# Earlier block maxima: VectorE's per-tile x scales move ahead of the gated product of the slot

## The chip, the cores and the metric

One Trainium2 chip, all 8 of its cores. Every core runs the same program on one batch row of the input; no core talks to another. The metric is the device time of one launch in microseconds (us), that of the slowest core. The engines of a core are named as the profile names them: PE (TensorE, matmuls and transposes), PEld (its weight loads), DVE (VectorE), ACT (ScalarE), POOL (GpSimd) and SP (the queue that issues DMAs). Each engine works through its own list of instructions in the order in which the program writes them, and waits at a semaphore where an instruction needs another engine's result.

## The reference

Input y is (8, 2048, 256) in float32. All weights are shared by the eight rows.

```python
q = (y @ Wq + bq) / sqrt(256);  k = y @ Wk + bk;  v = y @ Wv + bv
w = softmax(causal(q @ k.T))
x = layernorm(y + (w @ v) @ Wo + bo)

def fp4_quant_dequant(x):                       # blocks of 16 along the last axis
    scale = max(max(abs(block)) / 6, 1e-12)
    idx = searchsorted([.25, .75, 1.25, 1.75, 2.5, 3.5, 5], abs(block / scale))
    return GRID[idx] * sign(block) * scale

def fp4_linear(x, w):
    return fp4_quant_dequant(x) @ fp4_quant_dequant(w).T

h = silu(fp4_linear(x, w_gate)) * fp4_linear(x, w_up)     # 704 wide
out = layernorm(x + fp4_linear(h, w_down))
```

So each row of x needs, before it goes into the gate and up products, the maximum of the absolute values of its 16 blocks of 16, a size made from it, and the inverse of the size. These three steps are what the change moves.

## The kernel before

The 2048 tokens of a core are 16 tiles of 128. The program is a software pipeline over slots s = 0, 1, 2, ...; in slot s the attention of tile s is started (scores, row maximum, exponential), that of tile s - 1 is finished (product with the values, layer norm), and four older tiles are in the feed-forward part: the gate and up products and the gated product of tile s - 8 (m3 in the code), the quantization of h of tile s - 9 (m4), the down product of tile s - 10 (m5) and the second layer norm of tile s - 11 (m6). From slot 17 on there is no attention work left and another function, step_alone, writes the order. The tile whose gated product falls into slot s is s - 8, so the gated products of slots 8 to 15 are those of tiles 0 to 7.

Products are made in three parts (high by high, high by low, low by high), so PE issues three matmuls, lines 1168, 1169 and 1172, for each. For every operand that PE reads, ACT copies the high part out of PSUM and DVE subtracts it to get the low part (L936 for the probabilities, L941 for the values, L947 for x, L953 for h, L877 for the weights).

The quantization of an x tile m is spread over the engines and over slots. X_SLOT = (6, 8, 9, 10, 11, 11, 12, 12, 13, 13, 14, 14, 15, 15, 16, 17) names the slot in which tile m is quantized:

- DVE, at the end of slot X_SLOT[m] - 1: x_maxima (a reduction, L957, out xamax) and x_inverse (a tensor_scalar with two constants, L1029, out xsize, and a reciprocal, L1032, out xinv). Three instructions per tile.
- POOL in slot X_SLOT[m]: xv_divided (L404), after hv_divided (L453) of the h tile in its own list and ahead of residual (L596).
- ACT: the size (L730) and the scale (L735). DVE: xv_rounded (L410 and L413). POOL: xq_scaled (L419), and behind it root (L620), the power that makes 1/sqrt of the variance.

The order in DVE's list at the end of a slot is: rest_of_h (L953), xv_rounded (L410, L413) for the tiles of this slot, gated_product (L1003, which waits for PE's up product and for ACT's silu), h_maxima (L957 and L1011), h_inverse (L1018), in slots 7 and 8 rest_of_w for the last units of the weights (L877), then x_maxima and x_inverse for the tiles of the next slot. The next slot then begins with residual2 (L968, from slot 11 on), rest_of_v (L941), rest_of_x (L947), rest_of_p (L936) and the score maxima (L1050).

PE's list around the end of a slot is: weighted (the product with the values, psO), turn_h, gate_product, up_product, down_product (17 matmuls on psO), for slots 7 and 8 turn_unit for the units of UNITS_LAST, and then, in the next slot, values(t): six matmuls into score bank 2 that wait for h_done, which is gated_product of the slot before, since that bank held half of the up product. In slots 10 and later with a gated tile, everything else that PE does in the slot stands behind values. turn_p(s, 1) in slot 8 waits for the low part of weight unit 7.

x tiles are centred (centre1 on ACT, which writes nx1, the input of the maxima) in slot m + 2 for tiles 0 to 5 and in slot m + 1 from tile 6 (EARLY) on.

Of the kernel before, what the change touches and what calls it, by code (L numbers as in the profile page):

```python
# [42 lines left out]
EARLY = 6  # L43
# [29 lines left out]
def groups(i):  # L73

    return i // CHUNK + 1
# [5 lines left out]
def program(nc, y, Wq, bq, Wk, bk, Wv, bv, Wo, bo, wg, wu, wd, out):  # L81
    ctx = ExitStack()
    with ctx:
# [202 lines left out]
        def tile_at(s, lag):  # L286

            m = s - LEAD - lag
            return m if 0 <= m <= LAST else None

        def x_at_slot(s):

            return [m for m in range(TILES) if X_SLOT[m] == s]

        def attention_at(s):

            return s if 0 <= s <= LAST else None
# [44 lines left out]
        def after(tile, each=1, more=None):  # L342

            return tile * each + (each if more is None else more)
# [15 lines left out]
        def wait(eng, semaphore, value):  # L360
            if value > 0:
                eng.wait_ge(semaphore, value)
# [33 lines left out]
        def x_at(tile, stage):  # L396
            return x_quant[tile % 2], 4 * (tile // 2) + stage
# [9 lines left out]
        def xv_rounded(eng, m):  # L407
            size = xq[:, m % X_SLOTS, :]
            eng.wait_ge(x_abs, after(m))
            eng.scalar_tensor_tensor(out=xv[:, m % 2, :], in0=size, scalar=1.5 * SPREAD, in1=xv[:, m % 2, :],  # L410
                                     op0=ALU.max, op1=ALU.add).then_inc(x_at(m, 0)[0], 1)
            eng.wait_ge(*x_at(m, 2))
            eng.scalar_tensor_tensor(out=size, in0=size, scalar=1.5 * SPREAD,  # L413
                                     in1=xv[:, m % 2, :], op0=ALU.max, op1=ALU.subtract).then_inc(x_at(m, 0)[0], 1)
# [440 lines left out]
        def _(dve):  # L855
# [75 lines left out]
            def rest_of_p(tile, g):  # L931
                if tile is not None and g < groups(tile):
                    wait(dve, pT_hi_set, after_group(tile, g + 1))
                    slot = after_group(tile, g) % P_SLOTS
                    w = group_width(tile, g)
                    dve.tensor_tensor(pT_lo[:, slot, 0:w], psAB(g)[:, 0:w], pT_hi[:, slot, 0:w].bitcast(F32),  # L936
                                      ALU.subtract).then_inc(pT_lo_set, 1)

            def rest_of_v(t):
                dve.wait_ge(v_hi_set, after(t))  # L940
                dve.tensor_tensor(v_lo[:, t, :], value_bank[:, 0:H], v_hi[:, t, :].bitcast(F32),  # L941
                                  ALU.subtract).then_inc(v_lo_set, 1)

            def rest_of_x(tile):
                dve.wait_ge(xT_hi_set, after(tile))
                hi, lo = x_turned(tile)
                dve.tensor_tensor(lo, x_bank(tile)[:, 0:H], hi.bitcast(F32),  # L947
                                  ALU.subtract).then_inc(xT_lo_set, 1)
# [7 lines left out]
            def block_max(done, src, amax):  # L956
                dve.tensor_reduce(amax, blocks(src), AX.X, ALU.max, apply_absolute_value=True).then_inc(done, 1)  # L957
# [7 lines left out]
            def residual2(tile):  # L965
                wait(dve, c2_set, after(tile - 1))
                dve.wait_ge(down_done, after(tile))
                dve.scalar_tensor_tensor(out=nz2[:, :], in0=nx1[:, tile % N_SLOTS, :], scalar=rstd1(tile),  # L968
                                         in1=down_bank(tile), op0=ALU.mult,
                                         op1=ALU.add if h_by_vector(tile) else ALU.subtract).then_inc(ln2, 1)  # L970
# [49 lines left out]
            def x_maxima(tile):  # L1020
                wait(dve, nx1_set, after(tile))
                block_max(x_scale, nx1[:, tile % N_SLOTS, :], xamax[:, :])

            def x_inverse(tile):
                wait(dve, x_scale, after(tile, 3, 1))
                wait(dve, xscale_set, after(tile - 4))
                if tile >= 4:
                    wait(dve, *x_at(tile - 4, 1))
                dve.tensor_scalar(xsize[:, tile % 4, :], xamax[:, :], SIXTH * NUDGE, 1e-12 * NUDGE,  # L1029
                                  ALU.mult, ALU.max).then_inc(x_scale, 1)  # L1030
                wait(dve, x_scale, after(tile, 3, 2))
                dve.reciprocal(xinv[:, tile % 4, :], xsize[:, tile % 4, :]).then_inc(x_scale, 1)  # L1032

            def maximum(t, prev, m4):

                if groups(t) == 1:
                    wait(dve, scores_done, after_group(t, 1))
                    dve.tensor_reduce(neg_max[:, :], psS[:, 0:(t + 1) * P], AX.X, ALU.max,
                                      negate=True).then_inc(max_merged, 1)
                else:  # L1040
                    for c in range(groups(t)):
                        if c == groups(t) - 1:
                            rest_of_p(prev, 2)
                        dve.wait_ge(scores_done, after_group(t, c + 1))
                        lo, hi = score_cols(t, c)
                        if c == groups(t) - 1 and masked_late(t):
                            dve.tensor_tensor(psS[:, hi - P:hi], psS[:, hi - P:hi], mask[:, :],
                                              ALU.add).then_inc(masked, 1)
                            dve.wait_ge(masked, masks(t + 1))
                        dve.tensor_reduce(chunk_max[:, c:c + 1], psS[:, lo:hi], AX.X, ALU.max).then_inc(max_part, 1)  # L1050
                        if c == 0 and m4 is not None:
                            h_magics(m4)
                    wait(dve, max_part, maxima(t + 1))
                    dve.tensor_reduce(neg_max[:, :], chunk_max[:, 0:groups(t)], AX.X, ALU.max,
                                      negate=True).then_inc(max_merged, 1)
# [9 lines left out]
            def step(s):  # L1065
                t, prev = attention_at(s), attention_at(s - 1)
                m3, m4, m5, m6 = (tile_at(s, lag) for lag in (GATE, H_QUANT, DOWN_AT, LN2))
                if m6 is not None and t is not None:
                    residual2(m6)
                if t is not None:  # L1070
                    rest_of_v(t)
                if m3 is not None:
                    rest_of_x(m3)
                if m6 is not None and t is None:
                    residual2(m6)
                rest_of_p(prev, 0)
                rest_of_p(prev, 1)
                if t is not None:
                    maximum(t, prev, m4)
                else:  # L1080
                    rest_of_p(prev, 2)
                    if m4 is not None:
                        h_magics(m4)
                if m6 is not None:
                    stats2(m6)
                if t is not None:
                    exponent_bias(t)
                    if groups(t) == 1 and m4 is not None:
                        h_magics(m4)
                weights(s)  # L1090
                if m6 is not None:
                    moments2(s, m6)
                rest_of_p(prev, 3)
                if t is not None:
                    for item in chunk_work(t):
                        rest_of_work(*item)
                for n in UNITS_BESIDE.get(s, ()):
                    rest_of_w(n)
                if prev is not None:
                    residual1(prev)  # L1100
                if m5 is not None:
                    rest_of_h(m5, 0)
                if prev is not None:
                    moments1(s, prev)
                if m5 is not None:
                    rest_of_h(m5, 1)
                for m in x_at_slot(s):
                    xv_rounded(dve, m)
                if m3 is not None:
                    gated_product(m3)  # L1110
                m2 = tile_at(s + 1, GATE)
                if m2 is not None and x_turned_ahead(m2):
                    rest_of_x(m2)
                if m3 is not None:
                    h_maxima(m3)
                    h_inverse(m3)
                for n in UNITS_LAST.get(s, ()):
                    rest_of_w(n)
                for m in x_at_slot(s + 1):
                    x_maxima(m)  # L1120
                    x_inverse(m)

            def step_alone(s):
                m3, m4, m5, m6 = (tile_at(s, lag) for lag in (GATE, H_QUANT, DOWN_AT, LN2))
# [408 lines left out]
```

## Time and profile before

| | before |
|---|---|
| time, median of 3 runs | 311.3 us |
| lowest, highest | 311.27, 313.04 us |
| span of the profiled execution, slowest core (core 2) | 308.3 us |
| spans of all cores | 306.4 to 308.3 us |
| PE busy | 273.7 us (89%) |
| PEld busy | 254.6 us (83%) |
| DVE busy | 236.8 us (77%) |
| ACT busy | 165.4 us (54%) |
| POOL busy | 150.1 us (49%) |
| chain that ended last | DVE 40%, PE 39%, issue 7%, ACT 6% |

The span is from the first to the last instruction of the profiled execution; the device time of the runs has some 3.0 us around it (311.3 less 308.3). The profiled execution's own device time is not listed beside its span. "Busy" of PE is modelled from overlapping matmuls and is no measure of how well it is used; where PE waits is read from the gaps between the starts of its instructions. L numbers are lines of the kernel's file.

### The profile page before, as it was taken

To read this page: it belongs to the slowest core of one execution; us is meant where nothing else is said; L and a number is where in the kernel's file an instruction comes from. 1 tells how busy PE (TensorE), PEld (TensorE's weight loads), DVE (VectorE), ACT (ScalarE), POOL (GpSimd) and SP (SyncE) were. 2 spreads that over 40 slices of the span, in tenths; PEclk is the share of its full clock that TensorE was granted. 3 is DMA by queue.
4 is the path that set the end of the run, shared out by engine and by line. 5 is a ranking of instruction groups with operands and counts; after the bars stand their busy time and mean duration, and the time that the engine had idled before them with its cause. 6 is when DMAs were issued, how large, how long until landed. Compare 5 with 4: busy or idle time off the path is not lost.

```text
span 308.3 us, 5165 instructions; the slowest of 8 cores (306.4 to 308.3 us)
## 1 busy us (share of the span) xinstructions
PE 273.7 (89%) x1847; PEld 254.6 (83%) x1847; DVE 236.8 (77%) x515; ACT 165.4 (54%) x352; POOL 150.1 (49%) x150
## 2 busy tenths in 40 slices
PE   2487997998979999999999999999979988999963
PEld 2365985887869887979999898998979988999952
DVE  0567697877795969596887969789693999999893
ACT  1152464754437584936729376483843544656443
POOL 3056496187221756446573546626353645444512
PEclk9989599999999999999999999999999999999999
DMA  5930002000200000000000000000000000000001
GB/s 142 271 140 0 2 0 70 2 0 2 69 0 3 9 2 0 10 2 0 9 3 26 2 4 21 3 26 3 4 21 2 26 19 17 20 18 20 17 34 51
DMA packets 9291, 8.26 MB, mean 27 GB/s; under 512 B 1521, under 2 KB 9010, under 8 KB 9266
## 3 DMA queue, kind: packets, MB, share of 16 engines
q1 hardware_dynamic: 8448, 7.93, 8.4%
q8 instruction: 14, 0.23, 0.3%
q10 hardware_dynamic: 818, 0.00, 0.1%
q14 instruction: 11, 0.09, 0.1%
HBM read 5.31 MB, written 2.10 MB: 24 GB/s over the span
## 4 chain that ended last, share of the span: by engine, by line
DVE 40%; PE 39%; issue 7%; ACT 6%; DMA 3%; POOL 2%; SPq 1%; DVEq 0%; ACTq 0%; POOLq 0%
PE psS L1168 7%; PE psS L1172 6%; PE psS L1169 6%; PE psO L1168 4%; PE psO L1172 4%; PE psO L1169 4%; DVE xsize L1029 4%; DVE chunk_max L1050 3%; DVE pT_lo L936 3%; DVE hamax L957 3%; DVE ffn L1003 3%; DMA ffn<-in_L_ffn_w_up 3%; ACT probs L789 2%; DVE xamax L957 2%; PE psA L1344 1%
## 5 line engine op out<-in xcount | busy, mean ns | idle before, releaser
L1168 PE MATMUL psO<-v_hi,pT_hi 128*128 128x256 f32 x136 | 39.6, 291 | 2.3 <-DVE pT_lo L936 2.3
L1172 PE MATMUL psO<-v_hi,pT_lo 128*128 128x256 f32 x136 | 38.4, 283 | 0.0
L1169 PE MATMUL psO<-v_lo,pT_hi 128*128 128x256 f32 x136 | 38.4, 282 | 0.0
L789 ACT ACTIVATE probs<-psS,exp_bias 128x128 f32<-128x128 f32 (+15 forms) x16 | 18.7, 1170 | 32.6 <-DVE exp_bias L1062 32.5
L1168 PE MATMUL psS<-wgu_hi,xT_hi 128*128 128x352 f32 x96 | 32.0, 334 | 2.0 <-DVE xT_lo L947 1.6
L1168 PE MATMUL psS<-yT_hi,qT_hi 128*128 128x512 f32 (+3 forms) x80 | 31.5, 394 | 0.9 <-DVE qT_lo L886 0.6
L482 POOL TENSOR_TENSOR hq<-ffn,hscale 128x704 f32<-128x704 f32 x15 | 20.9, 1395 | 21.0 <-DVE ffn L464 20.0
L1169 PE MATMUL psS<-wgu_lo,xT_hi 128*128 128x352 f32 x96 | 30.9, 322 | 0.0
L1172 PE MATMUL psS<-wgu_hi,xT_lo 128*128 128x352 f32 x96 | 30.9, 322 | 0.0
L419 POOL TENSOR_TENSOR xq<-xq,xscale 128x256 f32<-128x256 f32 x16 | 10.2, 637 | 41.8 <-DVE xq L413 41.8
L1172 PE MATMUL psS<-yT_hi,qT_lo 128*128 128x512 f32 (+3 forms) x80 | 29.3, 367 | 0.0
L1169 PE MATMUL psS<-yT_lo,qT_hi 128*128 128x512 f32 (+3 forms) x80 | 29.3, 366 | 0.0
L1168 PEld LDWEIGHTS psO<-v_hi,pT_hi 128*128 128x128 f32 x136 | 25.9, 191 | 3.6 <-DVE pT_lo L936 3.5
L453 POOL TENSOR_TENSOR ffn<-ffn,hinv 128x704 f32<-128x704 f32 x15 | 20.9, 1390 | 16.2 <-DVE hinv L1018 16.2
L620 POOL TENSOR_TENSOR rstd<-ve,minus_half 128x2 f32<-128x2 f32 x26 | 18.1, 696 | 20.4 <-ACT ve L765 20.2
L1169 PEld LDWEIGHTS psO<-v_lo,pT_hi 128*128 128x128 f32 x136 | 26.0, 191 | 0.1
L1172 PEld LDWEIGHTS psO<-v_hi,pT_lo 128*128 128x128 f32 x136 | 26.0, 191 | 0.0
L711 ACT ACTIVATE pT_hi<-psA 128x512 fp32r<-128x512 f32 (+3 forms) x24 | 13.3, 555 | 21.2 <-PE psA L1295 21.2
L1168 PE MATMUL psO<-wd_hi,hT 128*128 128x256 f32 x83 | 23.5, 283 | 1.1 <-DVE hT L953 1.1
L1169 PE MATMUL psO<-wd_lo,hT 128*128 128x256 f32 x83 | 23.4, 281 | 0.0
L1172 PE MATMUL psO<-wd_hi,hT 128*128 128x256 f32 x83 | 23.4, 281 | 0.0
L470 POOL TENSOR_TENSOR ffn<-ffn 128x704 f32<-128x704 f32 x8 | 13.7, 1709 | 18.0 <-DVE ffn L963 18.0
(200 smaller groups left out, 895.9 us busy)
## 6 DMA issues: line engine op xcount, KB each, us to landing
y_in<-in_L_attn_y_all SPq DMA_DIRECT2D x4, 512.0 KB, 5.5
out<-x SPq DMA_DIRECT2D x16, 128.0 KB, 1.7
hq<-in_L_ffn_w_down SPq DMA_DIRECT2D x1, 704.0 KB, 9.7
ffn<-in_L_ffn_w_gate SPq DMA_DIRECT2D x1, 640.0 KB, 6.6
ffn<-in_L_ffn_w_up SPq DMA_DIRECT2D x1, 640.0 KB, 9.4
hT_x<-hT SPq DMA_DIRECT2D x14, 32.0 KB, 1.8
probs<-in_L_attn_Wq SPq DMA_DIRECT2D x1, 256.0 KB, 3.1
probs<-in_L_attn_Wk SPq DMA_DIRECT2D x1, 256.0 KB, 4.3
```

What stands on the lines that cost most here:

```text
L419: eng.tensor_tensor(blocks(xq[:, m % X_SLOTS, :]), blocks(xq[:, m % X_SLOTS, :]), spread(xscale[:, m % 2, :], H // BLOCK), ALU.mult).then_ ...
L453: eng.tensor_tensor(blocks(hv), blocks(h), spread(hinv[:, :], INNER // BLOCK), ALU.mult).then_inc(h_at(m, 0)[0], 1)
L470: eng.tensor_tensor(hv, hv, hp.bitcast(F32), ALU.add).then_inc(h_at(m, 0)[0], 1)
L482: eng.tensor_tensor(blocks(hq[:, m % 2, cols]), blocks(hp[:, cols].bitcast(F32)), spread(hscale[:, m % 2, scales], (cols.stop - cols.start ...
L620: pool.tensor_tensor(rstd[:, s, :], ve[:, :], minus_half[:, :], ALU.pow).then_inc(rstd_set, 1)
L711: act.activation(pT_hi[:, slot, 0:w], psAB(g)[:, 0:w], ACT.Copy).then_inc(pT_hi_set, 1)
L789: act.activation(probs[:, t % 2, 0:(t + 1) * P], psS[:, moved(t):moved(t) + (t + 1) * P], ACT.Exp, bias=exp_bias[:, t % 2:t % 2 + 1], accu ...
L957: dve.tensor_reduce(amax, blocks(src), AX.X, ALU.max, apply_absolute_value=True).then_inc(done, 1)
L1029: dve.tensor_scalar(xsize[:, tile % 4, :], xamax[:, :], SIXTH * NUDGE, 1e-12 * NUDGE, ALU.mult, ALU.max).then_inc(x_scale, 1)
L1168: pe.matmul(dst, a_hi, b_hi, start=first, stop=False)
L1169: pe.matmul(dst, a_hi, b_lo, start=False, stop=False)
L1172: return pe.matmul(dst, a_lo, b_hi, start=False, stop=last)
```

## The change

In step(s) of DVE's program, x_maxima and x_inverse of a tile that is quantized in slot s + 1 are issued ahead of gated_product instead of at the end of the slot, if the tile was centred in an earlier slot than s. The others stay at the end. By X_SLOT and the condition, the tiles that move are 0 (slot 5), 1 (slot 7), 2 (8), 3 (9), 4 and 5 (10), 6 and 7 (11), 8 and 9 (12), 10 and 11 (13) and 12 (14); tiles 13 (slot 14), 14 (15) and 15 (16) stay. In slots 5 and 7 there is no gated product; in slot 7 the tile moves ahead of rest_of_w of unit 7.

```diff
+        def centred_before(m, s):
+
+            return (m + 2 if m < EARLY else m + 1) < s
@@ step(s) of DVE
                 for m in x_at_slot(s):
                     xv_rounded(dve, m)
+                for m in x_at_slot(s + 1):
+                    if centred_before(m, s):
+                        x_maxima(m)
+                        x_inverse(m)
                 if m3 is not None:
                     gated_product(m3)
@@
                 for n in UNITS_LAST.get(s, ()):
                     rest_of_w(n)
                 for m in x_at_slot(s + 1):
-                    x_maxima(m)
-                    x_inverse(m)
+                    if not centred_before(m, s):
+                        x_maxima(m)
+                        x_inverse(m)
```

No instruction is added or removed, no DMA is touched, and no other engine's list changes.

## Rows read from the trace of the kernel before

**Rows 1.** Windows: one slot, from gated product to gated product; us, then busy per engine
```profile
167.50:186.26 18.76, 18.55 (x132) 17.31 (x131) 15.43 (x38) 11.96 (x24) 10.10 (x10) 1.00 0.04 11
```
**Rows 2.** Timeline of PE, first matmul of values(t) in slots 11 to 13 (start, duration)
```profile
131.78 0.28 PE L1168 MATMUL psS<-wvo_hi,yT_hi 128*128 128x258 f32 x1
...
150.63 0.28 PE L1168 MATMUL psS<-wvo_hi,yT_hi 128*128 128x258 f32 x1
...
168.43 0.39 PE L1168 MATMUL psS<-wvo_hi,yT_hi 128*128 128x258 f32 x1
```
**Rows 3.** Waits, all of the span: who waited for whom, us in total, times, longest
```profile
PE psA L1295 <- DVE pT_lo L936: 1.8, 3, 0.6
```
**Rows 4.** Timeline of PE: stalls of slots 9 and 13, idle time before in brackets
```profile
103.11 0.39 PE L1172 MATMUL psS<-yT_hi,qT_lo 128*128 128x512 f32 x1
104.12 0.33 PE L1295 MATMUL psA<-ident,probs 128*128 128x128 f32 x1 [0.63 <-DVE pT_lo L936]
...
109.17 0.43 PE L1168 MATMUL psS<-wgu_hi,xT_hi 128*128 128x352 f32 x1 [0.35 <-ACT probs L789]
...
173.50 0.50 PE L1168 MATMUL psS<-yT_hi,qT_hi 128*128 128x512 f32 x1 [0.21 <-DVE v_lo L941]
```
**Rows 5.** Timeline of DVE: gated product and moved block, slot 12 into 13
```profile
167.50 0.88 DVE L1003 TENSOR_TENSOR ffn<-ffn,psS 128x704 f32<-128x704 f32 x1
...
169.89 0.36 DVE L957 TENSOR_REDUCE xamax<-nx 128x16 f32<-128x256 f32 x1
170.29 1.19 DVE L1029 TENSOR_SCALAR xsize<-xamax 128x16 f32<-128x16 f32 x1
...
172.71 0.40 DVE L968 SCALAR_TENSOR_TENSOR nz<-nx,rstd,psO 128x256 f32<-128x256 f32 x1
```
**Rows 6.** Timeline of POOL beside it
```profile
167.72 0.62 POOL L419 TENSOR_TENSOR xq<-xq,xscale 128x256 f32<-128x256 f32 x1 [0.43 <-DVE xq L413]
168.30 0.70 POOL L620 TENSOR_TENSOR rstd<-ve,minus_half 128x2 f32<-128x2 f32 x1
170.06 1.39 POOL L453 TENSOR_TENSOR ffn<-ffn,hinv 128x704 f32<-128x704 f32 x1 [1.06 <-DVE hinv L1018]
```
**Rows 7.** Timeline of DVE, slot 7 into 8: unhindered block of tile 1
```profile
87.36 0.41 DVE L957 TENSOR_REDUCE xamax<-nx 128x16 f32<-128x256 f32 x1
87.80 0.17 DVE L1029 TENSOR_SCALAR xsize<-xamax 128x16 f32<-128x16 f32 x1
88.01 0.25 DVE L1032 RECIPROCAL xinv<-xsize 128x16 f32<-128x16 f32 x1
88.18 0.36 DVE L941 TENSOR_TENSOR v_lo<-psS,v_hi 128x256 fp32r<-128x256 f32 x1
```
**Rows 8.** Timeline of PE, slot 8: transposes that wait for weight unit 7
```profile
87.50 0.66 PE L1295 MATMUL psB<-ident,probs 128*128 128x128 f32 x4 [1.08 <-DVE wd_lo L877]
```
**Rows 9.** Timeline of DVE: gated products of slots 8 to 11, idle before them
```profile
98.58 0.89 DVE L1003 TENSOR_TENSOR ffn<-ffn,psS 128x704 f32<-128x704 f32 x1 [1.27 <-PE psS L1172]
...
113.40 0.89 DVE L1003 TENSOR_TENSOR ffn<-ffn,psS 128x704 f32<-128x704 f32 x1 [0.93 <-PE psS L1172]
...
130.06 0.89 DVE L1003 TENSOR_TENSOR ffn<-ffn,psS 128x704 f32<-128x704 f32 x1 [1.46 <-PE psS L1172]
...
148.91 0.89 DVE L1003 TENSOR_TENSOR ffn<-ffn,psS 128x704 f32<-128x704 f32 x1 [0.52 <-PE psS L1172]
```
**Rows 10.** Timeline of DVE, early: a tensor_scalar beside a full POOL list
```profile
44.28 1.55 DVE L866 TENSOR_SCALAR wscale<-winv 128x88 f32<-128x88 f32 x1
```
**Rows 11.** Timeline of POOL beside it
```profile
43.17 2.59 POOL L506 TENSOR_TENSOR ffn<-ffn,wscale 128x1408 f32<-128x1408 f32 x1
45.72 0.74 POOL L596 TENSOR_TENSOR yb<-y_in,vbias 128x256 f32<-128x256 f32 x1
```
**Rows 12.** Timeline of PE, slot 13: the transposes ahead of the last score chunk
```profile
174.99 0.60 PE L1295 MATMUL psA<-ident,probs 128*128 128x128 f32 x4
```
**Rows 13.** Timeline of ACT, slot 13: the copy of those transposes
```profile
175.63 0.60 ACT L711 ACTIVATE pT_hi<-psA 128x512 fp32r<-128x512 f32 x1 [3.35 <-PE psA L1295]
```
**Rows 14.** Timeline of DVE, slot 13: from their low part to the exponential's bias
```profile
177.12 0.68 DVE L936 TENSOR_TENSOR pT_lo<-psA,pT_hi 128x512 fp32r<-128x512 f32 x1
...
178.90 0.26 DVE L1062 TENSOR_SCALAR exp_bias<-neg_max,row_shift 128x1 f32<-128x1 f32 x1
```

## Prediction, made before the changed kernel was run

> **What bounds the kernel now.** I read the page first, then the windows of single slots, then the timelines of PE, DVE and POOL over slots 8 to 16, and the waits last. I call "slot" the stretch from one gated product (L1003) to the next. In slot 13 the window shows 18.55 us of PE busy in 18.76 us, at a granted clock of 1.00 [rows 1]. The slots beside it look alike. PE therefore sets the pace in these slots, and the change can win only what PE loses to DVE there. DVE is nearly as tight: in slots 12, 13 and 14 it goes into the gated product with no idle time before it, while in slots 8 to 11 it waited there for PE, for 1.27, 0.93, 1.46 and 0.52 us [rows 9].
>
> PE's losses to DVE are few. Three stalls of turn_p(s, 2) on the low part of the first probability group come to 1.8 us (slots 9, 10 and 11) [rows 3]. One on the exponential costs 0.35 us in slot 9, and one on v_lo 0.21 us in slot 13 [rows 4]. Each costs a little more than its idle figure, since the first instruction behind a stall is slow to fill: from L1172 at 103.11 to L1295 at 104.12 is 1.01 us, where undisturbed matmuls of that width follow each other by about 0.23, so a stall printed as 0.63 costs 0.78. I add 0.15 us to each of the five.
>
> The second thing to see is PE's values(t), which waits for h_done, the end of the gated product of the slot before. In slot 12 it starts at 150.63 [rows 2], when the gated product had ended at 148.91 + 0.89 = 149.80 [rows 9]: 0.83 us of slack, which is what remains of the down product's cover. In slot 13 it starts at 168.43 [rows 2] and the gated product ended at 167.50 + 0.88 = 168.38 [rows 5]: no slack. So DVE's place ahead of the gated product is on PE's path in the late slots.
>
> **What the change removes from the end of the slot.** Two tiles cost DVE 172.71 - 169.89 = 2.82 us there in slot 12 [rows 5]. Unhindered, a tile costs 88.18 - 87.36 = 0.82 us [rows 7]. The excess lies in the tensor_scalar L1029: 1.19 us against 0.17 [rows 5, 7]. It ends at 171.48, and POOL's L453, which h_inverse has just released, ends at 171.45 [rows 6]: this DVE instruction gets through only once POOL's is done. Ahead of the gated product there is no L453.
>
> **What it costs in the new place.** There POOL's L419 stands 0.22 us after the moved block can begin (167.72 against 167.50) and lasts until 168.34, and root (L620) follows at once until 169.00 [rows 5, 6]. Count from 167.50. The first reduction ends at 0.4; L1029 waits for the end of L419 and is done at about 0.9; reciprocal; second reduction to about 1.45; second L1029 just behind the end of root, 1.5; reciprocal; the gated product can start at 1.8. One tile takes 1.1. That L1029 gets between two POOL instructions that follow each other at once is seen at 44.28: L866 ends at 45.83, just behind L506 (45.76), although POOL's next one had already been begun at 45.72 [rows 10, 11]. So I take 1.8 and 1.1 us; the bounds are 2 x 0.82 = 1.64 without any waiting, and about 2.5 if POOL's root always goes first.
>
> **The sum, in PE's time.** Gains:
> - slots 9 to 11, three stalls on pT_lo: 1.8 + 3 x 0.15 = 2.25, as DVE enters these slots 0.8 to 2.2 us earlier.
> - slot 9, exponential: 0.35 + 0.15 = 0.5. Slot 13, v_lo: 0.21 + 0.15 = 0.36.
> - Together 3.1 us.
>
> Losses:
> - Slot 7: tile 1 moves ahead of rest_of_w of unit 7. PE stands idle 1.08 us for exactly that instruction [rows 8], so the block's 0.82 [rows 7] is all lost: 0.8.
> - Slot 8: one tile, 1.1, fits into 1.27 idle: 0. Slot 9: 1.1 against 0.93: 0.15. Slot 10: 1.8 against 1.46 is 0.35 late, and the slack before values (slot 10's gated product ended at 130.95, values started at 131.78: 0.83) hides it: 0 [rows 2, 9].
> - Slot 11: DVE has 0.52 idle and 0.83 slack, together 1.35, less 0.05 for the semaphore; 1.8 leaves 0.45.
> - Slot 12: no idle, no slack; 1.8, of which 0.45 is given back since PE is already that much late: 1.35.
> - Slot 13: PE is now 1.8 late, less the 0.36 of v_lo. DVE was behind PE here: the exponential's bias ended at 179.16, 10.7 after values. It can't be earlier than PE's transposes allow: these start 6.56 after values, 6.2 without the v_lo stall; ACT's copy starts 0.64 later and takes 0.60; from the low part to the end of the bias it is 2.04 [rows 12 to 14]. That is 9.5, so DVE wins back 1.2 on PE. It reaches the block at 186.26 + 1.8 - 1.2 = 186.9 and the end of the gated product at 186.9 + 1.8 + 0.9 = 189.6; PE ends its down product at about 187.4 + 1.45 = 188.85: 0.75.
> - Slot 14: one tile, with the same 1.2 won again: 0.
>
> Together 0.8 + 0.15 + 0.45 + 1.35 + 0.75 = 3.5 us. Net: 0.4 us slower, less about 0.3 for the small fill gaps at other joints where DVE is now early. I take +0.1: a span of 308.4 us, and 3.0 more around it gives 311.4 us. The profiled execution has no device time of its own in the rows, so the sum stands on its span; the runs' median is 311.3.
>
> New collisions of DVE's L963 with POOL's L404 and L596, which DVE now meets since it is early, I cost at nothing: DVE has some 1.2 us of lead there. If that lead is gone they cost up to 0.6 in each of three slots.
>
> **The rivals.**
> - *A, the forecast: gains and losses cancel.* 311.4. For it: 3.1 us of stalls gone, and values without slack. 50%.
> - *B, faster: the block hides.* DVE catches up on PE by more than 1.8 us in each of slots 12 and 13 (as the 2.82 us is gone from its list), so that of the losses only slot 7's 0.8, slot 9's 0.15 and slot 11's 0.45 stand: 1.4 - 3.1 = -1.7, 309.6; without slot 11's and slot 9's too, -2.3, 309.0. Against it: DVE's lead is capped by PE's own transposes [rows 12, 13]. It decides when the bias comes under 9.0 us behind values. 25%.
> - *C, slower: POOL keeps the port.* Where root follows L419 at once (slots 9, 11, 12, 13, 14), L1029 may have to let both pass, 0.66 us more each. Slots 9, 11, 12 and 13 pass it on in full and slot 14 in part: +2.9 on A, 314.2. It decides at an L1029 of more than 0.9 us in the new place. Against it stands the row at 44.28 [rows 10, 11]. 12%. By the Trainium skill (SBUF — State Buffer, section "SBUF: two separate sides") VectorE and GpSimd share one pair of ports under an exclusive lock held for a whole instruction, the loser blocking fully; that speaks against moving the block beside L419 and root, and this case's trace agrees on the blocking (1.19 us against 0.17).
> - *D, slower: no catching up.* DVE regains nothing on PE; each of slots 12, 13 and 14 hands on its block in full, 1.35 + 1.8 + 1.1, instead of 2.1: +2.2, 313.5. 8%.
> - *E, nothing happens:* the moved work only swaps places, stalls stay and slack is used up nowhere; 311.3. 5%.
>
> **How the numbers follow.** A is likeliest, so 311.4 us. Its own range is 310.0 to 312.8 (each of some ten terms is uncertain by 0.2 to 0.5). For 8 in 10, B and D belong in it, C's tail does not: 309.0 to 314.0. A measurement of this kernel tells apart about 1%, 3.1 us. Faster by over 1% means under 308.2: all stalls gained and more, only B's tail, 10%. Slower by over 1% means over 314.4: half of C and a little of D, 12%. Within 1%: 78%.
>
> **What would show it.** Right: the three waits of PE's psA on pT_lo are gone; a wait of PE's psS (wvo_hi) on DVE's L1003 is there in slots 12 to 14, with 0.4, 1.4 and 0.8 us; the wait for unit 7 in slot 8 grows from 1.08 to 1.9; L1029 in the new place has 0.4 to 0.6 us where it had 1.19; the bias comes 9.5 us after values in slot 13. Wrong: if the waits on L1003 are absent, it is B; if L1029 lasts over 0.9, it is C; if the last three grow slot by slot, it is D; if the pT_lo stalls stay, my gains were false.

## The result, and the profile after

| | before | changed |
|---|---|---|
| time, median | 311.54 us (14 runs) | 313.25 us (14 runs) |
| ratio to before, 95% interval | | 1.0045 [1.0023, 1.0067] |
| span of the profiled execution, slowest core | 308.3 us | 311.4 us |
| DVE busy | 236.8 us | 233.2 us |
| chain that ended last | DVE 40%, PE 39% | PE 45%, DVE 31% |

The change makes the kernel 0.45% slower, about 1.4 us, within the 1% band. The predicted value was 311.4 us, in a range of 309.0 to 314.0. Line numbers of the changed kernel are 4 (PE: 9) higher than before for the same instruction: L1003 is now L1007, L1029 is L1033, L1168 is L1177, L1295 is L1304.

The slowest core of the changed kernel's profile is core 7, which is behind the others by 1 to 3 us already where slot 8 begins. I read core 5, whose span of 309.3 us lies close to the middle. The spans and clocks of the cores:

```profile
core: us from the first to the last instruction, mean granted TensorE clock
core 0: 308.5 us, clock 0.988
...
core 5: 309.3 us, clock 0.979
...
core 7: 311.4 us, clock 0.975
```

First the late slots. Timeline of PE, core 5, where values(t) meets the gated product in slot 13 (it answers to [rows 2]):

```profile
168.24 0.28 PE L1387 MATMUL psO<-wd_hi,hT 128*128 128x256 f32 x1
169.51 0.39 PE L1177 MATMUL psS<-wvo_hi,yT_hi 128*128 128x258 f32 x1 [0.99 <-DVE ffn L1007]
```

The down product ends, and PE waits 0.99 us for the gated product. In slot 12 the same wait is 0.23 us and in slot 14 it is 0.56 us:

```profile
150.64 0.39 PE L1177 MATMUL psS<-wvo_hi,yT_hi 128*128 128x258 f32 x1 [0.23 <-DVE ffn L1007]
...
188.69 0.39 PE L1177 MATMUL psS<-wvo_hi,yT_hi 128*128 128x258 f32 x1 [0.56 <-DVE ffn L1007]
```

They sum up in the waits of core 5, with the 0.22 us of slot 10 that was there before as well:

```profile
PE psS L1177 <- DVE ffn L1007: 2.0, 4, 1.0
```

The row of [rows 3] has no counterpart any more: PE's psA no longer waits for pT_lo. The moved block itself, on DVE and beside it on POOL (it answers to [rows 5, 6]):

```profile
166.78 0.41 DVE L961 TENSOR_REDUCE xamax<-nx 128x16 f32<-128x256 f32 x1
167.22 0.43 DVE L1033 TENSOR_SCALAR xsize<-xamax 128x16 f32<-128x16 f32 x1
167.69 0.25 DVE L1036 RECIPROCAL xinv<-xsize 128x16 f32<-128x16 f32 x1
167.85 0.36 DVE L961 TENSOR_REDUCE xamax<-nx 128x16 f32<-128x256 f32 x1
168.25 0.17 DVE L1033 TENSOR_SCALAR xsize<-xamax 128x16 f32<-128x16 f32 x1
168.46 0.25 DVE L1036 RECIPROCAL xinv<-xsize 128x16 f32<-128x16 f32 x1
168.63 0.83 DVE L1007 TENSOR_TENSOR ffn<-ffn,psS 128x704 f32<-128x704 f32 x1
```
```profile
167.00 0.62 POOL L423 TENSOR_TENSOR xq<-xq,xscale 128x256 f32<-128x256 f32 x1 [0.42 <-DVE xq L417]
167.58 0.70 POOL L624 TENSOR_TENSOR rstd<-ve,minus_half 128x2 f32<-128x2 f32 x1
```

Two tiles take 168.63 - 166.78 = 1.85 us here, against 2.82 us at the end of the slot. The first L1033 ends at 167.65, just behind POOL's L423 at 167.62, and lasts 0.43 us. The second begins at 168.25, while POOL's root (L624) runs until 168.28, and takes 0.17. Root does not hinder this instruction at all, though [rows 7] call the block of tile 1 unhindered and the prediction lets L1029 wait for root: in the kernel before, root ran beside that very block, its L1029 (87.80 to 87.97) wholly inside it.

```profile
87.67 0.69 POOL L620 TENSOR_TENSOR rstd<-ve,minus_half 128x2 f32<-128x2 f32 x1 [6.69 <-ACT ve L765]
```

Over all cores of six of the kernels traced here (before, changed, slots 8 to 10, slots 11 to 14, and the two with the blocks behind the gated product), 128 of these tensor_scalar instructions overlap a root and no other POOL instruction, and each took 0.17 or 0.18 us.

Now slot 8. Timeline of PE on core 5 and on core 0 (it answers to [rows 8]):

```profile
85.07 0.44 PE L1290 MATMUL psS<-ident,xq 128*128 128x128 f32 x2 [1.35 <-DVE wd_lo L881]
85.34 0.60 PE L1304 MATMUL psA<-ident,probs 128*128 128x128 f32 x4
87.79 0.66 PE L1304 MATMUL psB<-ident,probs 128*128 128x128 f32 x4 [1.85 <-DVE wd_lo L881]
88.20 0.53 PE L1177 MATMUL psS<-yT_hi,qT_hi 128*128 128x384 f32 x1
88.53 0.52 PE L1178 MATMUL psS<-yT_lo,qT_hi 128*128 128x384 f32 x1
88.85 0.52 PE L1181 MATMUL psS<-yT_hi,qT_lo 128*128 128x384 f32 x1
```
```profile
88.42 0.66 PE L1304 MATMUL psB<-ident,probs 128*128 128x128 f32 x4 [1.85 <-DVE wd_lo L881]
88.83 0.42 PE L1177 MATMUL psS<-yT_hi,qT_hi 128*128 128x384 f32 x1
89.09 0.34 PE L1178 MATMUL psS<-yT_lo,qT_hi 128*128 128x384 f32 x1
89.27 0.33 PE L1181 MATMUL psS<-yT_hi,qT_lo 128*128 128x384 f32 x1
```

The wait for unit 7 has grown from 1.08 to 1.85 us, as forecast. What was not forecast is behind it on core 5: the score matmuls follow each other by 0.32 us, where core 0 has 0.18 us. The windows of 88 to 92 and 92 to 96 us, first core 5, then core 0 (the column behind POOL's is the granted clock), show why:

```profile
88.00:92.00 4.00, 4.00 (x15) 3.64 (x14) 2.28 (x5) 0.90 (x2) 1.17 (x2) 0.57 0.00 0
92.00:96.00 4.00, 4.00 (x34) 3.92 (x34) 1.85 (x5) 1.52 (x3) 0.00 (x0) 1.00 0.00 0
```
```profile
88.00:92.00 4.00, 3.58 (x22) 3.32 (x23) 3.25 (x7) 1.53 (x4) 1.80 (x3) 1.00 0.00 0
92.00:96.00 4.00, 4.00 (x34) 4.00 (x34) 2.01 (x7) 2.43 (x6) 0.00 (x0) 1.00 0.01 4
```

On core 5 the granted clock is 0.57 in the first window, which is the lower of the two levels (1.2 GHz) for most of it, and 1.00 after it. On core 0 it stays 1.00. Cores 2, 3, 5, 6 and 7 lose the clock, cores 0, 1 and 4 don't.

To keep the start of the kernel out of it, which differs by up to 3 us from core to core, I split each core's trace at three instructions: unit 7's transposes on PE, the probabilities' transposes into psB that wait for unit 7, and the gated products of slots 8 and 16 on DVE. All numbers are differences of starts in the timelines, and agree between the cores of one kernel to about 0.1 us, with two exceptions: the third stretch of the kernel before runs from 142.92 to 143.16 us, and one low-clock core of slots 8 to 10 had 12.43 in the second stretch. The names of the rows are those of the experiments below. Each count of cores is from one traced execution.

```text
us from ... to          unit 7 to psB   psB to slot 8's gated    slot 8's to slot 16's   cores that
                                        full clock / low clock   gated product           lost the clock
before                  4.61            11.08 / -                143.0                   0 of 8
changed                 5.39            11.07 / 12.63            142.15                  5 of 8
tile 1 stays            4.61            11.08 / 12.63            142.15                  3 of 8
tile 1 alone            5.38            11.06 / 12.62            142.97                  6 of 8
changed, filled         5.38            11.08 / -                142.12                  0 of 8
slots 8 to 10           4.63            11.07 / 12.65            140.84                  2 of 8
slots 11 to 14          4.63            11.09 / 12.64            144.39                  1 of 8
changed, unit 7 early   3.39            12.37 / -                142.06                  0 of 8
behind gated            4.62            11.08 / 12.62            138.65                  1 of 8
behind gated, u7 early  3.39            12.28 / -                138.67                  0 of 8
```

So the change loses 0.78 us in the first stretch and 1.55 us more in the second on a core that loses the clock, and gains 0.85 us in the third. On a core that keeps the clock the balance is -0.07 us, on one that loses it +1.48 us. The measured +1.4 us (0.7 to 2.1), the time of the slowest of eight cores, lies by the second figure. But that figure is the whole difference only if the slowest core never lost the clock before the change and always does after it, and the table shows that a wait of 1.08 us can cost the clock too: kernels with that wait lost it on 7 of 40 cores, the two with a bare wait of 1.85 us on 11 of 16. By these shares an average core pays (11/16 - 7/40) x 1.55 = 0.8 us more for the clock, and its balance is about +0.7 us, an estimate at the lower end of the measured interval. These are the rows that the experiments test.

### The profile page after: what moved, and what is told of

Same layout as the page of the kernel before. It is cut to its first block, busy times and chain, and to the rows that moved or that the text cites. A ratio compares the mean times of both kernels' runs of the same rounds, so it can differ in the third digit from the quotient of the medians.

```text
span 311.4 us, 5165 instructions; the slowest of 8 cores (308.3 to 311.4 us)
## 1 busy us (share of the span) xinstructions
PE 275.4 (88%) x1847; PEld 256.5 (82%) x1847; DVE 233.2 (75%) x515; ACT 165.5 (53%) x352; POOL 149.9 (48%) x150
## 4 chain that ended last, share of the span: by engine, by line
PE 45%; DVE 31%; ACT 8%; issue 8%; DMA 3%; POOL 3%; SPq 1%; POOLq 0%; DVEq 0%; ACTq 0%
PE psS L1177 8%; PE psS L1181 7%; PE psS L1178 7%; PE psO L1181 4%; PE psO L1177 4%; PE psO L1178 4%; DMA ffn<-in_L_ffn_w_up 3%; PE psS L1193 3%; DVE pT_lo L940 2%; DVE ffn L1007 2%; DVE chunk_max L1054 2%; DVE xsize L1033 2%; ACT probs L793 2%; PE psA L1304 2%; DVE hamax L961 1%
## 5 line engine op out<-in xcount | busy, mean ns | idle before, releaser
L1177 PE MATMUL psO<-v_hi,pT_hi 128*128 128x256 f32 x136 | 39.6, 291 | 2.3 <-DVE pT_lo L940 2.3
L423 POOL TENSOR_TENSOR xq<-xq,xscale 128x256 f32<-128x256 f32 x16 | 10.2, 637 | 49.7 <-DVE xq L417 49.7
L1177 PE MATMUL psS<-wgu_hi,xT_hi 128*128 128x352 f32 x96 | 32.0, 334 | 2.0 <-DVE xT_lo L951 1.6
L1177 PE MATMUL psS<-yT_hi,qT_hi 128*128 128x512 f32 (+3 forms) x80 | 31.4, 392 | 1.0 <-DVE qT_lo L890 1.0
L457 POOL TENSOR_TENSOR ffn<-ffn,hinv 128x704 f32<-128x704 f32 x15 | 20.9, 1390 | 22.1 <-DVE hinv L1022 22.1
L1177 PEld LDWEIGHTS psO<-v_hi,pT_hi 128*128 128x128 f32 x136 | 25.9, 191 | 3.7 <-DVE pT_lo L940 3.5
L624 POOL TENSOR_TENSOR rstd<-ve,minus_half 128x2 f32<-128x2 f32 x26 | 18.1, 697 | 20.6 <-ACT ve L769 20.5
L1054 DVE TENSOR_REDUCE chunk_max<-psS 128x1 f32<-128x512 f32 (+2 forms) x36 | 22.0, 618 | 4.0 <-PE psS L1181 3.7
L1177 PE MATMUL psO<-wd_hi,hT 128*128 128x256 f32 x83 | 23.5, 283 | 1.1 <-DVE hT L957 1.1
```

What stands on the lines that cost most here:

```text
L423: eng.tensor_tensor(blocks(xq[:, m % X_SLOTS, :]), blocks(xq[:, m % X_SLOTS, :]), spread(xscale[:, m % 2, :], H // BLOCK), ALU.mult).then_ ...
L457: eng.tensor_tensor(blocks(hv), blocks(h), spread(hinv[:, :], INNER // BLOCK), ALU.mult).then_inc(h_at(m, 0)[0], 1)
L624: pool.tensor_tensor(rstd[:, s, :], ve[:, :], minus_half[:, :], ALU.pow).then_inc(rstd_set, 1)
L1177: pe.matmul(dst, a_hi, b_hi, start=first, stop=False)
```

## The experiments

All ratios are to the kernel before on the same chip. They compare slowest cores, and which core that is hangs on its start as well. The mean of the spans of all eight cores, over the executions that the ratios use, is steadier; the last column has what the three stretches of the table above give at full clock.

```text
mean span, us            before, beside it   this kernel   difference   stretches, full clock
tile 1 stays             308.7               307.6         -1.1         -0.85
tile 1 alone             308.7               310.3         +1.6         +0.7
changed, filled          308.7               308.4         -0.2         -0.1
slots 8 to 10            308.4               306.1         -2.3         -2.15
slots 11 to 14           308.4               309.4         +1.1         +1.4
changed, unit 7 early    308.4               307.1         -1.2         -0.9
behind gated             308.7               303.8         -4.9         -4.35
behind gated, u7 early   308.4               303.4         -5.0         -4.35
```

The changed kernel's own executions have a mean of 309.2 us; for them the spans of the kernel before are not on record, and against 308.4 and 308.7 of the other sessions it is +0.5 to +0.8 us, where the estimate above says +0.7. The stretches end at the gated product of slot 16; behind it the two kernels with the blocks behind the gated product gain another 0.5 us. What the clock costs where it is lost, 1.55 us a core, is not in the last column.

**Tile 1 stays.** The change, but with tile 1's block left behind unit 7.

```diff
-            return (m + 2 if m < EARLY else m + 1) < s
+            return m != 1 and (m + 2 if m < EARLY else m + 1) < s
```

> The change, but with tile 1 left where it was (slot 7, behind weight unit 7). Theory S (slot 8 is where the change loses: 0.8 us for the block ahead of unit 7, and 1.55 us more on cores whose granted clock then falls to the lower level): from the transposes of unit 7 to the first gated product 15.7 us as before, granted clock 1.00 there, from the first gated product to that of slot 16 142.15 us as in the changed kernel; span and time 0.85 us under before, ratio about 0.997. Theory L (the late slots lose it, the block ahead of the gated product where values has no slack): same as the changed kernel, ratio about 1.0045. Theory N (start of the kernel, the arrival of the weights, differed by chance): ratio unchanged, too.

Measured: ratio 0.9951 [0.9920, 0.9981], that is 1.5 us faster (0.6 to 2.5), with the first and third stretch at 4.61 and 142.15 us. The added wait of slot 8 hangs on tile 1 alone, and without it the change is a gain, so theories L and N, which would have left the ratio at 1.0045, fall. (Tile 0, moved in slot 5, is in this kernel too; it was not tested by itself.) One thing was missed: three cores lose the clock all the same, behind a wait of 1.08 us only. Windows 84 to 88 and 88 to 92 us of core 1:

```profile
84.00:88.00 4.00, 1.94 (x13) 1.70 (x14) 3.72 (x12) 2.18 (x8) 0.89 (x2) 0.94 0.00 0
88.00:92.00 4.00, 4.00 (x16) 3.54 (x15) 2.41 (x5) 0.70 (x2) 1.10 (x2) 0.63 0.00 0
```

**Tile 1 alone.** The kernel before, with this one move.

```diff
-            return (m + 2 if m < EARLY else m + 1) < s
+            return m == 1
```

> The kernel before, with the move of tile 1 alone. Theory S: PE's wait for unit 7 grows from 1.08 to 1.85 us; unit 7's transposes to the first gated product 16.45 us on cores that keep the full clock and 18.0 us on those that lose it for some us; from there to slot 16 143.0 us as before; the slowest core is one of the slowed ones, so time 2.3 us over before, ratio 1.0075. Theory L: 0.8 us over before at most, ratio 1.0025.

Measured: ratio 1.0046 [1.0016, 1.0076], 1.4 us slower (0.5 to 2.4), by its centre less than the 1.0075 that I expected of a slowed slowest core and more than the 1.0025 of the block alone; the interval takes in both. The stretches are 5.38 and 142.97 us, and six cores lose the clock. This one block in the wrong place costs as much as the whole change did. The forecast took the kernel before as never losing the clock; the first experiment shows that a kernel with the same wait can, so part of the 1.55 us is likely in the baseline too. The mean spans bear this out: +1.6 us, where the wait of 0.77 us and the estimated 0.8 us for the clock make 1.57. How much of it the slowest core pays before and after stays open.

**Changed, filled.** PE is given 14 transposes of the identity while it waits.

```diff
                 if tile is not None and g < groups(tile):
+                    if g == 1 and s == UNIT_SLOT_END - 1:
+                        for _ in range(14):
+                            pe.transpose(psS[:, 0:P], ident[:, :], ident[:, :])
```

> The changed kernel, with 14 transposes of the identity into a free PSUM bank added on PE where it waits for unit 7 in slot 8 (1.5 us of work in the 1.85 us of waiting; the bank is overwritten by the scores, nothing of the result changes). If the low clock in slot 8 follows from PE's idle 1.85 us, the clock is 1.00 on all cores there, unit 7's transposes to the first gated product 16.45 us on all, and the time is about equal to before, ratio 1.000. If the low clock has another cause (a limit in time, the chip's load), some cores still show 18.0 us and the ratio stays 1.0045. If the added work itself delays PE, the wait for unit 7 is gone and the stretch is over 16.5 at full clock.

Timeline of PE, core 5:

```profile
84.33 0.44 PE L1290 MATMUL psS<-ident,xq 128*128 128x128 f32 x2 [1.33 <-DVE wd_lo L881]
84.60 0.60 PE L1307 MATMUL psA<-ident,probs 128*128 128x128 f32 x4
85.04 1.69 PE L1301 MATMUL psS<-ident 128*128 128x128 f32 x14
87.06 0.66 PE L1307 MATMUL psB<-ident,probs 128*128 128x128 f32 x4 [0.32 <-DVE wd_lo L881]
```

Windows 84 to 88 and 88 to 92 us of the same core:

```profile
84.00:88.00 4.00, 3.35 (x27) 3.11 (x28) 3.72 (x12) 2.13 (x7) 1.54 (x3) 1.00 0.00 0
88.00:92.00 4.00, 4.00 (x29) 3.73 (x28) 3.12 (x8) 0.35 (x1) 0.43 (x1) 1.00 0.00 0
```

Measured: ratio 0.9988 [0.9959, 1.0017]. The transposes into psB start as late as in the changed kernel (5.38 us after unit 7), but the granted clock is 1.00 on all eight cores and the second stretch is 11.08 us on each. Useless work on PE makes the changed kernel faster (its ratio was 1.0045, and the two intervals don't meet). PE still waits for DVE until the same moment, and only its idle time is filled, so the low clock follows from PE's idle time there. The wait of 1.35 us ahead of it is still there and on these eight cores it does not cost the clock by itself. This is the run that shows the cause of the miss.

**Slots 8 to 10** and **slots 11 to 14**, each alone, in the kernel before.

```diff
-            return (m + 2 if m < EARLY else m + 1) < s
+            return 2 <= m <= 5          # the other: 6 <= m <= 12
```

> The kernel before, with tiles 2 to 5 alone moved ahead of the gated product (slots 8 to 10, where DVE has idle time ahead of it). If gains and losses of the change lie in different slots as the changed kernel's stretches say, this one has the gains alone: the three waits of psA on pT_lo gone, no wait of values on the gated product over 0.25 us, first gated product to that of slot 16 about 140.9 us (143.0 before less 0.65, 0.8 and 0.65), unit 7's transposes to the first gated product as before (15.7, or 17.25 on a core that loses the clock), ratio about 0.993. If instead DVE's list as a whole is what counts, it is between before and the changed kernel without tile 1 (142.15), about 142.6.

> The kernel before, with tiles 6 to 12 alone moved (slots 11 to 14, where DVE has little or no idle time ahead of the gated product). By slots: waits of values on the gated product of 0.2, 1.0 and 0.55 us in slots 12 to 14, the three waits of psA on pT_lo in slots 9 to 11 stay, first gated product to that of slot 16 about 144.2 us (142.15 of the changed kernel plus the 2.1 us that the early slots gain), ratio about 1.004. If the late moves cost nothing by themselves, 143.0 and 1.000.

Measured: 0.9908 [0.9875, 0.9941] and 140.84 us for the early slots; 1.0021 [0.9999, 1.0042] and 144.39 us for the late ones. Waits of PE, of the late kernel, core 1; the early one has no row of psA on pT_lo:

```profile
PE psS L1177 <- DVE ffn L1007: 2.0, 4, 1.0
PE psA L1304 <- DVE pT_lo L940: 1.7, 3, 0.6
```

Both parts came within 0.2 us of their forecast. As these forecasts were drawn from the changed kernel's own slots, what this tests is that the parts act by themselves, and in the traces they add up: -2.16 + 1.39 = -0.77 against the whole change's -0.85. The early move is a gain of 2.9 us (1.8 to 3.9) by the runs, more than the 2.16 us of the trace, though within the interval. The late move is a loss of 1.39 us in the trace; by the runs, whose interval just reaches 1, it is not quite shown.

In the ratios the parts do not add up: slots 8 to 10, slots 11 to 14 and tile 1 alone multiply to 0.9975, give or take about 0.005 (an estimate from their intervals), where the whole change has 1.0045 [1.0023, 1.0067]. The mean spans do (-2.3 + 1.1 + 1.6 = +0.4, against +0.5 to +0.8), so the surplus seems to be one of the slowest cores and not of all; what made it stays open.

**Changed, unit 7 early.** The changed kernel, with the subtraction of unit 7 moved ahead of the layer norm of slot 7.

```diff
                 for n in UNITS_BESIDE.get(s, ()):
                     rest_of_w(n)
+                if s == 7:
+                    rest_of_w(7)
                 if prev is not None:
                     residual1(prev)
 ...
-                for n in UNITS_LAST.get(s, ()):
+                for n in UNITS_LAST.get(s, ()) if s != 7 else ():
                     rest_of_w(n)
```

> The changed kernel, with rest_of_w of unit 7 moved up ahead of residual1 of slot 7, so that tile 1's block no longer stands ahead of it. If slot 8's loss is that order alone, unit 7's transposes to the first gated product fall from 16.45 or 18.0 us to 14.5 to 15.1 us at full clock, and the 142.15 us behind it stay: ratio about 0.993. If tile 1's earlier block costs something by itself, it shows in that stretch.

Measured: 0.9955 [0.9927, 0.9982]. The wait for unit 7 is gone (3.39 us), and no core loses the clock. But the forecast of 14.5 to 15.1 us for the two stretches together failed: they are 3.39 + 12.37 = 15.76 us. Against the changed kernel's 16.46 us at full clock that saves 0.7, against the kernel before nothing. PE waits 0.91 us for the exponential at the gate product of slot 8, a wait that the last kernel below has too.

**Behind the gated product.** The blocks from slot 8 on stand between gated_product and h_maxima.

```diff
                 if m3 is not None:
+                    for m in x_at_slot(s + 1):
+                        x_maxima(m)
+                        x_inverse(m)
                     h_maxima(m3)
                     h_inverse(m3)
                 for n in UNITS_LAST.get(s, ()):
                     rest_of_w(n)
-                for m in x_at_slot(s + 1):
-                    x_maxima(m)
-                    x_inverse(m)
+                if m3 is None:
+                    for m in x_at_slot(s + 1):
+                        x_maxima(m)
+                        x_inverse(m)
```

> The kernel before, with the blocks of all tiles from slot 8 on put between gated_product and h_maxima; tile 1 stays behind unit 7. Nothing stands ahead of the gated product, so values should not wait for it; the block meets POOL's root instead of L453, so L1029 should last 0.2 to 0.5 us, not 1.19, which takes 0.6 to 1.07 us a slot from DVE's list. Expected: the three waits of psA on pT_lo gone or under 0.2 each, the wait of PE on xT_lo in slot 16 down from 1.64 to about 0.7, first gated product to that of slot 16 139.5 to 140.5 us (before 143.0), time 2.8 to 4.5 us under before, ratio 0.988. Against it: h_inverse comes 1.7 us later, and if POOL's hv_divided and ACT's size of h then reach DVE's L963 late, a new wait stands there and the gain is under 1 us.

Timeline of DVE, core 0, slot 12, and POOL's root beside it:

```profile
164.44 0.87 DVE L1003 TENSOR_TENSOR ffn<-ffn,psS 128x704 f32<-128x704 f32 x1
165.24 0.41 DVE L957 TENSOR_REDUCE xamax<-nx 128x16 f32<-128x256 f32 x1
165.68 0.17 DVE L1029 TENSOR_SCALAR xsize<-xamax 128x16 f32<-128x16 f32 x1
...
166.84 0.83 DVE L957 TENSOR_REDUCE hamax<-ffn 128x44 f32<-128x704 f32 x1
...
171.03 1.03 DVE L963 TENSOR_SCALAR ffn<-ffn 128x704 fp32r<-128x704 f32 x1
```
```profile
165.24 0.70 POOL L620 TENSOR_TENSOR rstd<-ve,minus_half 128x2 f32<-128x2 f32 x1
```

PE's wait on xT_lo in slot 16, first in the kernel before (core 2), then here (where the high by high product is line 1172):

```profile
229.91 0.43 PE L1168 MATMUL psS<-wgu_hi,xT_hi 128*128 128x352 f32 x1 [1.64 <-DVE xT_lo L947]
```
```profile
225.32 0.43 PE L1172 MATMUL psS<-wgu_hi,xT_hi 128*128 128x352 f32 x1 [0.50 <-DVE xT_lo L947]
```

Measured: 0.9841 [0.9803, 0.9878], 4.9 us faster (3.8 to 6.1), and 138.65 us in the third stretch, 4.35 us less than before and 0.85 us below the lower end of the forecast. Another 0.5 us went behind the gated product of slot 16 (66.25 us from there to the end, 66.75 before). The block takes 166.84 - 165.24 = 1.60 us for two tiles. L1029 is not held up: POOL has done with L419 by then, L453 has not been released, and root, which runs from 165.24 to 165.94, leaves the L1029 of 165.68 at its 0.17 us. The three waits of psA on pT_lo are gone but for 0.15 us in slot 9, and the wait on xT_lo in slot 16 fell from 1.64 to 0.50 us. The collision that I had costed at nothing exists: L963 takes 1.03 us, not 0.52. It costs nothing visible here. Two things differ from the kernel before at once, the shorter block and its place ahead of h_inverse; no run here takes them apart.

**Behind the gated product, unit 7 early.** Both edits together.

> The version with the blocks between gated_product and h_maxima, and besides with DVE's rest_of_w of unit 7 moved up, ahead of residual1 of slot 7. PE's wait of 1.08 us for unit 7 goes, unit 7's transposes to the first gated product 14.5 us on all cores (15.7 before) if the layer norm of slot 7, which is now 0.6 us later, holds nobody up, 15.1 if it does; with the shorter idle time no core loses the clock there. First gated product to slot 16 138.65 as without it. Time 1 to 2 us under that version, ratio to before 0.980.

Measured: 0.9834 [0.9807, 0.9860], the best ratio, but not apart from the version without unit 7's move; the 1 to 2 us forecast over it did not come. The third stretch is 138.67 us and no core loses the clock; the first two give 15.67 us, not 14.5 to 15.1. PE's timeline, core 1, names the new wait:

```profile
95.79 0.43 PE L1174 MATMUL psS<-wgu_hi,xT_hi 128*128 128x352 f32 x1 [0.91 <-ACT probs L789]
```

Since residual1 is 0.6 us later, ACT's centring and the copies behind it in its list are late, DVE's v_lo has to wait for them (0.39 us idle), and the exponential's bias ends no earlier relative to unit 7. The stall moved; what is left as a gain, if any, is that the clock isn't lost.

## Why the prediction was right, and where it missed

The time lies inside the range of 309.0 to 314.0, at 313.25 us against 311.4, and the band (within 1%) was the likeliest. But it lies outside the forecast's own range of 310.0 to 312.8 and next to the 313.5 of rival D, whose mechanism did not occur. The width of the range took in a term that was missing from the sum: the clock in slot 8. Step by step:

- **PE sets the pace, gains only where PE waits for DVE.** Right in direction. The three stalls on pT_lo went, forecast at 2.25 us. The move of tiles 2 to 5 alone gave 2.16, but that is all that it gave, and its terms in the sum were 2.25 + 0.5 - 0.15 = 2.6.
- **The wait on the exponential in slot 9, 0.5 us.** Wrong: it is still 0.33 us in the changed kernel (core 5, the line below this list). DVE's bias came earlier, but so did PE, which had lost its own stall of 0.78 us ahead of it. I counted two waits in a row on PE as if both could be won by one shift of DVE.
- **The price of the block in the new place, 1.8 us for two tiles.** Right: 1.85. L1033 took 0.43 and 0.17 us, in the forecast 0.4 to 0.6. The wait for root in it was not real, and cost the sum nothing: the second L1033 came at 1.47 us by DVE's own list, when root was just ending.
- **Losses at values in slots 12 to 14: 0.45, 1.35, 0.75 us.** The idle times are 0.23, 0.99 and 0.56; with 0.15 for the refill they are 0.38, 1.14 and 0.71. Right in place and order, the middle one 0.2 too large. That DVE wins back time on PE in between is borne out: the bias ends at 178.85 on core 5, 9.34 us after values at 169.51 (forecast 9.5, before 10.7).
- **Late and early parts together, without slot 7:** forecast about -0.7 us by the terms, measured -0.85. That closeness is partly luck. The early part was forecast at -2.6 and gave -2.16; the late part was forecast at 0.45 + 1.35 + 0.75 - 0.36 = +2.2 and gave +1.39; and the 0.3 us for small fill gaps was a guess. The errors of 0.4 and 0.8 us pull in opposite directions. Part of the second is the slot behind the last moved tile: from the gated product of slot 14 to that of slot 15 it is 20.00 us before and 19.53 us in the changed kernel and in slots 11 to 14 alone, a gain of 0.47 us that the sum had at nothing and that no run here explains.
- **Slot 7, 0.8 us.** The term itself is right, 0.78. This is also the step that failed: it was priced as a delay and nothing else. Behind a wait of 1.85 us, itself behind another of 1.35 us with under 1 us of transposes between them, the granted clock fell on five of eight cores, and that costs 1.55 us on each of them. With the wait filled it fell on none. I had read a clock of 1.00 in a late slot and did not ask what a longer wait does to it.

```profile
110.31 0.43 PE L1177 MATMUL psS<-wgu_hi,xT_hi 128*128 128x352 f32 x1 [0.33 <-ACT probs L793]
```

The rivals: B (the block hides) falls with the measured waits on L1007, and D (no catching up) with their order, 0.23, 0.99 and 0.56, which does not grow slot by slot. C (POOL keeps the port) falls with L1033 at 0.43 us, but for another reason than the prediction gave: root, the second instruction of C's pair, does not hold this tensor_scalar up at all. The exclusive lock that the prediction cites shows beside L423 and L457, not beside root; there the measurement decides. That DVE gets in between two POOL instructions which both do hinder it is seen in the changed kernel, core 5, at the end of slot 14, where tile 13 stays:

```profile
209.22 1.39 POOL L457 TENSOR_TENSOR ffn<-ffn,hinv 128x704 f32<-128x704 f32 x1 [2.09 <-DVE hinv L1022]
210.57 0.62 POOL L408 TENSOR_TENSOR xv<-nx,xinv 128x256 f32<-128x256 f32 x1
```
```profile
209.45 1.19 DVE L1033 TENSOR_SCALAR xsize<-xamax 128x16 f32<-128x16 f32 x1
```

L1033 ends at 210.64, 0.03 us behind L457's 210.61, with L408 recorded as begun at 210.57. E falls with the stalls that went. (The times of C and D are 0.1 us under what their own terms give.) The lock works the other way round as well. In the changed kernel, slot 12, core 5, first DVE, then POOL:

```profile
154.73 0.52 DVE L967 TENSOR_SCALAR ffn<-ffn 128x704 fp32r<-128x704 f32 x1
```
```profile
154.78 1.06 POOL L600 TENSOR_TENSOR yb<-y_in,vbias 128x256 f32<-128x256 f32 x1
```

DVE's L967 came first and kept its 0.52 us; POOL's L600, begun 0.05 us later, took 1.06 instead of 0.74 [rows 11]. By the Trainium skill (SBUF — State Buffer, section "Who interferes with whom"), issue order decides which engine blocks; the trace agrees.

## What to carry to other kernels

Before moving a block within one engine's list, look at both neighbours for what their successors release on other engines: behind h_inverse the tensor_scalar paid 1.19 us to an instruction that h_inverse had just let loose, between gated_product and h_maxima it paid nothing, and the kernel with the blocks there was 4.9 us faster. Ahead of an instruction that the pacing engine waits for, a block is free only up to the idle time plus the slack there; measure both slot by slot, and move only where they cover it (slots 8 to 10 gained 2.16 us, slots 11 to 14 lost 1.39, both in the traces). A longer wait on PE had two prices here, the wait (0.78 us) and the clock that may be gone behind it (1.55 us); compare the granted clock of all cores around it, as one core doesn't show it.

## What the runs showed of the hardware that was not expected

- The granted clock fell in slot 8 on 5 and 6 of 8 cores behind a wait of 1.85 us, on 3, 2, 1, 1 and 0 of 8 behind one of 1.08 us (7 of 40), and on 0 of 24 where the wait was filled with transposes (8 cores) or taken away (16), all with the same wait of about 1.35 us ahead. The same program thus loses or keeps it from core to core, at 1.55 us apiece.
- Not every POOL instruction hinders a DVE tensor_scalar. POOL's root, a tensor_tensor of 128x2 with a power that takes 0.70 us, left it at 0.17 or 0.18 us in all 128 overlaps, where L453 made it last up to 1.19 us and L423 (L419 in the kernel before) 0.43.
- A DVE tensor_scalar that waits for POOL gets in between two POOL instructions that follow each other at once: at the end of slot 14 it ended at 210.64, POOL's L457 at 210.61, and POOL's L408 was recorded from 210.57.
